# Value products in pairs of units, and Mamba's second-half sum on Pool with a decay bank for each half

**Profiler page.** One profiled execution on the slowest core, in us unless ns is written; L12 is line 12 of the kernel. 1 busy time (PEld: TensorE's weight loads), 2 busy tenths in 40 slices (PEclk: granted clock), 3 DMA queues, 4 the chain that ended last, 5 costly groups with the idle time before them and its releaser, 6 DMA issues.

```text
span 5067.1 us, 78547 instructions
## 1 busy us (share of the span) xinstructions
PE 3738.8 (74%) x26058; PEld 2373.0 (47%) x26058; DVE 3032.4 (60%) x7031; ACT 2023.0 (40%) x3182; POOL 923.4 (18%) x1314
## 2 busy tenths in 40 slices
PE   3858878766877797766786787876588688786655
PEld 1645545323664464533465545543356455453333
DVE  2434883776554586478455378467655558737834
ACT  1223445343333443534333344544334344453422
POOL 0000330331000123133001023133100012303300
PEclk6979999878888998987798899988799799897767
DMA  6020021222121003030321102122211200213121
GB/s 213 1 94 12 26 76 43 86 76 100 53 84 59 21 27 104 10 127 31 110 79 47 55 34 72 47 82 76 102 53 59 82 15 28 73 45 120 34 96 44
DMA packets 181704, 328.76 MB, mean 65 GB/s; under 512 B 13265, under 2 KB 122161, under 8 KB 180913
## 3 DMA queue, kind: packets, MB, share of 16 engines
q1 hardware_dynamic: 181296, 323.59, 18.7%
HBM read 231.87 MB, written 91.67 MB: 64 GB/s over the span
## 4 chain that ended last, share of the span: by engine, by line
issue 38%; PE 32%; DVE 12%; POOL 7%; DMA 5%; ACT 5%; SPq 2%; DVEq 0%; POOLq 0%; ACTq 0%
PE bank L1645 4%; POOL sb_big L1973 4%; PE bank L1656 3%; PE bank L1860 3%; PE bank L988 2%; PE bank L967 2%; POOL sb_rs L1413 2%; DVE sb_big L2075 2%; PE bank L492 2%; PE bank L547 2%; DMA sb_big<-key_parts 1%; DMA sb_big<-query_parts 1%; PE bank L915 1%; PE bank L970 1%; PE bank L946 1%
## 5 line engine op out<-in xcount | busy, mean ns | idle before, releaser
L1973 POOL TENSOR_TENSOR sb_big<-sb_big 128x512 f32<-128x512 f32 x384 | 496.6, 1299 | 862.3 <-PE bank L1860 534.2
L1860 PE MATMUL bank<-sb_big,sb_weights_const 128*128 128x512 f32 x768 | 482.0, 714 | 87.4 <-DVE sb_big L2080 85.6
L1936 ACT ACTIVATE bank<-sb_big,sb_Aneg 128x512 f32<-128x512 f32 x512 | 351.9, 687 | 422.5 <-DVE sb_big L2075 312.6
L2075 DVE TENSOR_TENSOR_SCAN sb_big<-bank,sb_big 128x512 f32<-128x512 f32 x384 | 467.4, 1217 | 82.8 <-ACT bank L1936 73.5
L1116 ACT ACTIVATE sb_big<-bank 77x512 f32<-77x512 f32 (+1 forms) x512 | 302.5, 592 | 454.0 <-PE bank L988 411.4
L967 PE MATMUL bank<-sb_big 128*77 128x128 bf16 (+1 forms) x2560 | 356.6, 230 | 164.5 <-issue 72.1
L1231 DVE TENSOR_REDUCE sb_small<-bank 128x4 f32<-128x308 f32 (+1 forms) x512 | 265.8, 525 | 318.9 <-PE bank L946 311.8
L1413 POOL TENSOR_TENSOR sb_rs<-sb_ve,sb_weights_const 128x4 f32<-128x4 f32 x112 | 113.6, 1015 | 1821.9 <-DVE sb_ve L1399 1821.9
L967 PEld LDWEIGHTS bank<-sb_big 128*77 128x77 bf16 (+1 forms) x2560 | 267.7, 115 | 261.8 <-issue 202.9
L970 PE MATMUL bank<-sb_topT,sb_pick 128*77 128x128 bf16 (+1 forms) x2048 | 298.9, 226 | 0.0
L1656 PE MATMUL bank<-sb_weights_L1f,sb_big 128*128 128x128 f32 x2048 | 280.6, 281 | 12.3 <-DVE sb_x L1725 11.7
(11 more groups left out here) (334 smaller groups left out, 7717.3 us busy)
## 6 DMA issues: line engine op xcount, KB each, us to landing
sb_big<-query_parts SPq DMA_DIRECT2D x160, 512.0 KB, 6.6
sb_big<-state_rows SPq DMA_DIRECT2D x128, 512.0 KB, 3.8
query_parts<-sb_big SPq DMA_DIRECT2D x120, 384.0 KB, 3.3
sb_big<-key_parts SPq DMA_DIRECT2D x64, 512.0 KB, 9.0
sb_big<-context_key_parts SPq DMA_DIRECT2D x64, 308.0 KB, 3.5
key_parts<-sb_big SPq DMA_DIRECT2D x48, 384.0 KB, 4.4
context_key_parts<-sb_big SPq DMA_DIRECT2D x48, 231.0 KB, 3.9
sb_big<-masked_key_parts SPq DMA_DIRECT2D x32, 308.0 KB, 3.8
```

What stands on the lines that cost most here:

```text
L1860: last = pe.matmul(m.bank[s][2 + half][:, :], m.const["ident"], M.h(s, 2 * (n % 2) + half), start=n == 0, stop=n == NS - 1)
L1936: act.activation(M.dA(s), M.dl(s, half), ACT.Exp, scale=m.Aneg[:, NS * half + n:NS * half + n + 1])\
L1973: pool.tensor_tensor(M.h(s, 2 * (n % 2) + half), M.b_rows(s, n // 2)[:, n % 2, :], M.du(s, half), ALU.mult)\
L2075: dve.tensor_tensor_scan(h, M.dA(s), h, 0.0, ALU.mult, ALU.add)\
```

**Starting point.**

| what | value |
| --- | --- |
| median of 3 runs | 5074.99 us (5069.9 to 5075.92) |
| the profiled execution | 5068.93 us, its span 5067.1 us |
| PE busy | 3738.8 us (74%) |
| DVE busy | 3032.4 us (60%) |
| ACT busy | 2023.0 us (40%) |
| POOL busy | 923.4 us (18%) |
| chain that ended last | issue 38%, PE 32%, DVE 12%, POOL 7% |

**Reference program.**

```python
scores = jnp.einsum('bhsd,bhtd->bhst', qh, kh) / scale
attn = jax.nn.softmax(scores, axis=-1)
out = jnp.einsum('bhst,bhtd->bhsd', attn, vh)
```

```python
def step(h, inp):
    d, b, c, ut = inp
    dA = jnp.exp(d[:, :, None] * A)
    h = dA * h + (d * ut)[:, :, None] * b[:, None, :]
    y = jnp.einsum('bdn,bn->bd', h, c)
    return (h, y)
...
return ys.transpose(1, 0, 2) + u * D
```

**Patch.** In the attention, the products with the values are issued for two units back to back in every second tick, and the transposed probabilities have three buffers in place of two. In Mamba, the decay has one bank for each half (bank 0 and bank 3). The sum over the states stays on PE for the first half; for the second half Pool adds each product to an array `y1` in SBUF, which DVE clears once for each direction.

```diff
-        if 0 <= tick - self.pv_lag < self.units:
-            out.append(("pv", tick - self.pv_lag))
+        pair = tick - self.pv_lag - 1
+        if pair % 2 == 0 and 0 <= pair < self.units:
+            out += [("pv", pair), ("pv", pair + 1)]
...
     def pT(self, s, u):
-        return cut(self.m.big[s], 8768 + 512 * (u % 2), 4, T)[0:self.Tk]
+
+        if u % 3 == 2:
+            return cut(self.m.xT[s], 0, 4, T)[0:self.Tk]
+        return cut(self.m.big[s], 8768 + 512 * (u % 3), 4, T)[0:self.Tk]
...
-        if u >= 2:
-            act.wait_ge(*g.at("pv", (A.key, u - 2)))
+        if u >= 3:
+            act.wait_ge(*g.at("pv", (A.key, u - 3)))
...
-    def dA(self, s):
-        return self.m.bank[s][0][:, :]
+    def dA(self, s, half):
+        return self.m.bank[s][3 * half][:, :]
+
+    def y1(self, s):
+        return cut(self.m.big[s], 5424, N)
...
-            for half in range(2):
-                yield M.scan_at(way, n, 0.6 + 0.5 * half)
-                if half == 1 and n + 1 < NS:
-                    spread(n + 1)
-                pe.wait_ge(*g.at("sc_d", (way, n, "out", half)))
-                if n == 0:
-                    g.wait_free(pe, free, s, 2 + half)
-                last = pe.matmul(m.bank[s][2 + half][:, :], m.const["ident"], M.h(s, 2 * (n % 2) + half),
-                                 start=n == 0, stop=n == NS - 1)
-                last.then_inc(*g.one("sc_y", (way, n, half)))
...
+            yield M.scan_at(way, n, 0.6)
+            pe.wait_ge(*g.at("sc_d", (way, n, "out", 0)))
+            if n == 0:
+                g.wait_free(pe, free, s, 2)
+            pe.matmul(m.bank[s][2][:, :], m.const["ident"], M.h(s, 2 * (n % 2)), start=n == 0, stop=n == NS - 1)\
+              .then_inc(*g.one("sc_y", (way, n)))
+            if n + 1 < NS:
+                yield M.scan_at(way, n, 1.1)
+                spread(n + 1)
...
-                yield M.at(way, 0.13) if n + half == 0 else M.scan_at(way, n - 1 + half, 0.9 - 0.5 * half)
+                yield M.at(way, 0.13) if n == 0 else M.scan_at(way, n - 1, 0.4 + 0.5 * half)
...
-                if half == 1:
-                    act.wait_ge(*g.at("sc_d", (way, n, "scan", 0)))
-                elif n >= 1:
-                    act.wait_ge(*g.at("sc_d", (way, n - 1, "scan", 1)))
-                act.activation(M.dA(s), M.dl(s, half), ACT.Exp,
+                else:
+                    act.wait_ge(*g.at("sc_d", (way, n - 1, "scan", half)))
+                act.activation(M.dA(s, half), M.dl(s, half), ACT.Exp,
...
-                if n >= 2:
-                    pool.wait_ge(*g.at("sc_y", (way, n - 2, half)))
+                if n >= 2 and half == 0:
+                    pool.wait_ge(*g.at("sc_y", (way, n - 2)))
+                elif n >= 2:
+                    pool.wait_ge(*g.at("sc_y1", (way, n - 2)))
...
+            if n >= 1:
+                yield M.scan_at(way, n - 1, 1.2)
+                mamba_sum(pool, g, M, way, n - 1)
+        yield M.scan_at(way, NS - 1, 1.2)
+        mamba_sum(pool, g, M, way, NS - 1)
+
+
+def mamba_sum(pool, g, M, way, n):
+    s = g.s
+    pool.wait_ge(*g.at("sc_d", (way, n, "out", 1)))
+    pool.wait_ge(*g.at("mb_d", ("clear", way)) if n == 0 else g.at("sc_y1", (way, n - 1)))
+    pool.tensor_tensor(M.y1(s), M.y1(s), M.h(s, 2 * (n % 2) + 1), ALU.add).then_inc(*g.one("sc_y1", (way, n)))
...
+                if n == 0 and half == 0:
+                    dve.wait_ge(*g.at("mb_d", ("parts", way)))
+                    dve.memset(M.y1(s), 0.0).then_inc(*g.one("mb_d", ("clear", way)))
...
-                                     in1=m.bank[s][2 + half][:, :].rearrange("p (b t) -> p b t", t=T),
+                                     in1=(m.bank[s][2][:, :] if half == 0 else M.y1(s)).rearrange("p (b t) -> p b t", t=T),
```

More of the change, by code:

```diff
@@ L207 @@
     proj="PE: a projection is in PSUM", proj_a="ACT has taken a projection", proj_d="DVE has taken a projection",
-    proj_p="Pool has finished a projection",
+    proj_p="Pool has finished a projection or cleared Mamba's edges",
     scores="PE: scores", shift="DVE: a step of the softmax's shift", prob="ACT: exponentials",
@@ L216 @@
     dn_d="DVE: expert's output added",
-    mb_pe="PE: Mamba", mb_a="ACT: Mamba", mb_d="DVE: Mamba", mb_p="Pool: Mamba",
+    mb_pe="PE: Mamba", mb_a="ACT: Mamba", mb_d="DVE: Mamba",
     sc_bc="PE: a row of C on all partitions", sc_da="ACT: decay", sc_d="DVE: scan", sc_y="PE: state added to y",
-    sc_in="Pool: a state's input",
+    sc_in="Pool: a state's input", sc_y1="Pool: state added to the second half's y",
     qf_pe="PE: quantised network", qf_a="ACT: quantised network", qf_d="DVE: quantised network",
@@ L1236, in causal_products @@
         dve.wait_ge(*g.at("turn", (A.key, u)))
-        if u >= 2:
-            dve.wait_ge(*g.at("pv", (A.key, u - 2)))
+        if u >= 3:
+            dve.wait_ge(*g.at("pv", (A.key, u - 3)))
         dve.tensor_tensor(A.pT(s, u), A.psum(s, ("shifted", u))[:, :].rearrange("p (a c) -> p a c", c=T),
@@ L1852, in mamba_pe @@
         for n in range(NS):
-            for half in range(2):
-                yield M.scan_at(way, n, 0.6 + 0.5 * half)
-                if half == 1 and n + 1 < NS:
-                    spread(n + 1)
-                pe.wait_ge(*g.at("sc_d", (way, n, "out", half)))
-                if n == 0:
-                    g.wait_free(pe, free, s, 2 + half)
-                last = pe.matmul(m.bank[s][2 + half][:, :], m.const["ident"], M.h(s, 2 * (n % 2) + half),
-                                 start=n == 0, stop=n == NS - 1)
-                last.then_inc(*g.one("sc_y", (way, n, half)))
-                free[s, 2 + half] = ("mb_d", ("yd", way, half))
+            yield M.scan_at(way, n, 0.6)
[7 more added lines that the diff above has]
+                spread(n + 1)
+        free[s, 2] = ("mb_d", ("yd", way, 0))
+        free[s, 3] = ("sc_d", (way, NS - 1, "scan", 1))
         yield M.at(way, 0.98)
-        free[s, 0] = ("sc_d", (way, NS - 1, "scan", 1))
+        free[s, 0] = ("sc_d", (way, NS - 1, "scan", 0))
         g.wait_free(pe, free, s, 0)
@@ L1959, in mamba_pool @@
             last = pool.memset(M.xi(s, half)[:, :, at:at + 3], 0.0)
-    last.then_inc(*g.one("mb_p", "pad"))
+    last.then_inc(*g.one("proj_p", ("L2a", "pad")))
     for way in range(2):
@@ L2001, in mamba_dve @@
            .then_inc(*g.one("mb_d", ("xi", half)))
-    dve.wait_ge(*g.at("mb_p", "pad"))
+    dve.wait_ge(*g.at("proj_p", ("L2a", "pad")))
     dve.tensor_tensor(m.x[s][:, :, :], m.x[s][:, :, :], m.xn[s][:, :, :], ALU.add)\
@@ L2074, in mamba_dve @@
                 h = M.h(s, 2 * (n % 2) + half)
-                dve.tensor_tensor_scan(h, M.dA(s), h, 0.0, ALU.mult, ALU.add)\
+                dve.tensor_tensor_scan(h, M.dA(s, half), h, 0.0, ALU.mult, ALU.add)\
                    .then_inc(*g.one("sc_d", (way, n, "scan", half)))
@@ L2083, in mamba_dve @@
             yield M.at(way, 0.96)
-            dve.wait_ge(*g.at("sc_y", (way, NS - 1, half)))
             dve.wait_ge(*g.at("sc_in", (way, NS - 1, half)))
+            dve.wait_ge(*g.at("sc_y" if half == 0 else "sc_y1", (way, NS - 1)))
             dve.scalar_tensor_tensor(out=M.timed(M.du(s, half), way),
```

**Predicted.** No single engine was taken to bound the kernel where the change acts; PE and DVE wait for each other. 110 (PE's relief) + 50 (decay bank) + 45 (values) - 45 (clock, Pool) = 160 us less: 4915 us, between 4820 and 5035.

**Effect.** Change in run time: -2.7%.

The changed kernel takes 4937.52 us (4932.4 to 4943.57, 4 runs) against 5072.49 us before (5069.9 to 5075.92, 4 runs): 0.9734 of the time before, 95% interval 0.9717 to 0.9751, or 135 us less. The profiled execution took 4933.59 us with a span of 4931.5 us.

The account below looks back on a forecast made before the run.

Parts of the forecast that it names:

- what the third buffer is worth: Attention: the third buffer frees ACT's exponentials from waiting, but ACT has slack; no separate gain was given.
- what the gaps around the value products are: Attention: idle gaps of 0.27 us before and 0.22 after a unit's products; pairs remove up to 320, 70 to 157 us.
- Values: Attention: pairing the value products saves 70 to 157 us of gaps; 45 counted, as PE is not always last.
- The decay bank: Mamba: a second bank removes DVE's wait for ACT ahead of the scan, about 98 us in both groups; half counted, 50.
- PE's relief: Mamba: half of the sum's 660 us, 330 us, leaves PE for Pool; a third of it counted, 110 us.
- PE's waits for DVE remain: Mamba: PE still waits for DVE, so only a third of the 330 us taken off PE counts, 110.
- The clock: With fewer matmuls PE's clock, 0.79 in one Mamba stretch, may fall; 45 us taken back together with Pool's longer queue.
- The way to a slower kernel: Mamba: Pool, waiting in order, delays scans by 0.8 us in 256 steps, ending at about 5110 us; slower: chance 0.12.
- the two things put against the gain: PE's clock may fall with fewer matmuls, and Pool's queue gets longer; 45 us taken back for both.

Follow-up runs that it names:

- the value part alone: The kernel before with the value products in pairs of units and the third buffer, nothing of Mamba: 4999.1 us, 0.9861 of before.
- the Mamba part alone: The kernel before with the second half's sum on Pool and a decay bank for each half, value products as they were: 4991.31 us, 0.9835.
- the bank alone in PSUM: The kernel before with the second half's decay in PSUM bank 3, PE summing both halves into bank 2: 5038.64 us, 0.9941.
- the sum on Pool alone: The kernel before with the second half's sum moved to Pool, one decay bank for both halves as before: 5053.41 us, 0.9953.

**Why the prediction was partly right.**

The forecast was 4915 us, 160 us less than before, within 4820 to 5035 us; 135 us were measured. The direction and the time held. Two steps had the wrong mechanism (what the third buffer is worth, and what the gaps around the value products are), and that the sum came out near is in part luck: the values brought more than was counted and by another way, Mamba brought less, and the two parts together gave 19 us less than their separate gains.

- The cause. About half of the gain comes from the attention and half from Mamba: with the value part alone the kernel took 4999.1 us (about 70 us less), with the Mamba part alone 4991.31 us (about 84 less). In the attention it is the third buffer of the transposed probabilities: with it alone the kernel took 5010.68 us, about 60 us less. In Mamba it is two things taken away at once, PE's work on the second half's sum and the scan's wait for the decay: alone they brought 24 and 31 us, together 84.

- Values: 45 us were forecast and about 70 measured, from another place. The prediction counted gaps around the value products and said that the third buffer frees ACT's exponentials from waiting, "but ACT has slack". That step failed. ACT was busy only 40% of the span, but its instructions go in the program's order, and it stood 411.4 us behind value products. The buffer alone ended that wait and brought 60 us; the stretches from the first exponential of a softmax sublayer to its last became 65 us shorter in sum (1071 to 1006). Whether the wait reached the end through the other stream's work behind it on ACT, or through the PSUM bank that the waiting exponential holds, was not taken apart.

- The gaps themselves were misread. The 0.27 us before and 0.22 us after a unit's value products (a unit is four heads of one sequence, eight products) are idle time of the weight loads, not of PE's matmuls. A wide matmul starts 0.16 us before the modelled end of the one ahead of it; at both borders of the narrow products it is 0.07 us. So a unit loses about 0.09 us at each border, some 0.2 us in all, and not 0.49 us. Sixteen products take 0.62 us in place of twice 0.41, which makes 0.2 us for each of 320 pairs, an estimate of 64 us, where the prediction had 70 to 157. PE's busy time fell by 49.5 us by the pairs, but it stood idle 34.9 us longer, and beyond the buffer no gain of the pairs is shown. The Trainium skill, page "TensorEngine Tiling (Array Packing)", section "Tiling Modes", says that a change of tiling mode drains TensorE; the smaller overlap at these borders, 0.07 us in place of 0.16, agrees with it, if the narrow products run in a mode of their own, which the profile does not name.

- The decay bank: 50 us were forecast, 31 measured with the bank alone in PSUM (22 to 39 by its interval; the profiled execution, the fastest of four, gained 46). The wait for ACT did vanish (105.5 us in both buffer groups, where the prediction estimated 98 and counted half), but by the median less than a third of it was on the path. In this run PE added both halves into one bank, so the work was that of the kernel before, but the output was not the reference's.

- PE's relief: 110 us were forecast less 45 for the clock and Pool, 65 in all. Measured are 53 us with the two banks in place and 24 us with one. The sum took 482.0 + 156.9 = 639 us before, not the 660 of the prediction. PE's busy time fell by 146 us with the Mamba part alone (3738.8 to 3592.6), not by the 319 us that half of the sum had taken before: the other 173 us went to a lower clock on the work that stayed. An instruction of the sum that stayed took 816 ns in place of 714, and the granted clock was 0.832 in place of 0.862. That PE's waits for DVE remain was right; those ahead of the sum and of the row of C even grew, from 87.4 + 5.7 + 212.7 = 306 us to 199.0 + 145.8 = 345 us in the changed kernel.

- The clock: that it may fall was forecast, and in the two Mambas of the second pass it went from 0.93 to 0.88 and from 0.80 to 0.76. In an execution with the sum on Pool alone, the first direction of the first stream's scans took 120 us in the two passes where the clock ended at 0.83, and 115.4 and 112.6 us in the two where it ended at 1.00; before the change it took 116 us, always with 1.00 at the end. The Trainium skill, page "TensorE: Matmul & The Clock Gate", section "Part 1: The HAM clock gate", says that TensorE is throttled by default and activity releases it; the two Mambas before the change agree with it, with 0.93 where PE was busy 250.46 of 302 us and 0.80 where it was busy 190.26 of 282. What let the clock fall at the end of that direction, where PE was busy 18.7 of 20 us, these rows do not show.

- The way to a slower kernel, that Pool's longer queue delays the scans, did not come about. The scans' wait for Pool was 7.2 us before and 4.9 after, and Pool's products took 1295 ns in place of 1299 with 313 us more work on that engine. Of the two things put against the gain, Pool and the clock, only the clock is seen.

- Open: whether bank and sum together bring much more than 24 + 31 us, and why. That either wait hides behind the other is what one expects of two engines that wait for each other, but no row singles it out. In the profiled executions the stretches of the scans by themselves nearly add up (1652 us before, 1617 with the sum alone, 1603 with the bank alone, 1558 with both: 35 + 49 against 94). Outside these stretches the kernels with the sum on Pool took about 21 us more than the kernel before, with one bank as with two, and the kernel with the bank alone 3 us more; the whole executions became 13 us (sum alone), 46 us (bank alone) and 71 us (both) shorter. So the traces leave about 12 us to explain, the medians 29, and the runs of one kernel differ by up to 28 us.

**What to carry to other kernels.**

An engine that is busy 40% of the time can still hold up the others when its instructions go in a fixed order: look at what its instructions wait for, and if it is a buffer that a later step frees, try one more buffer before rearranging the later step. When work is taken off TensorE in stretches where it is not full, count in the lower clock of the work that stays there: of 319 us taken away here, 146 came off its busy time. Before counting an idle gap as time to be won, see whether it stands on the row of the weight loads or on that of the matmuls: here 0.49 us on the one was about 0.2 us on the other. Where two engines hand work to and fro, try the relief of both at once; here they gave 24 and 31 us alone and 84 together, though how much of the excess is real is uncertain.

**What the runs showed of the hardware that was not expected.**

A scan with both inputs in SBUF has the same median as one with an input in PSUM (1215 and 1212 ns), but beside Pool's SBUF work single ones took up to 2334 ns, and Pool's products up to 2283 ns in place of about 1300. With one input of the scan in PSUM, no scan beside such Pool products took more than 1226 ns before the change or 1224 ns after it.

A change between wide matmuls and matmuls with 9 columns of weights costs PE about 0.09 us, either way: a matmul then starts 0.07 us before the modelled end of the one ahead, in place of 0.16 us among wide ones (an estimate from the timeline of the kernel before). Idle times of 0.22 to 0.32 us stand on the weight loads at the same places.
